# A cross-attention and top-2 expert kernel: other routes through memory for the two batches' expert rows, and score chunks in pairs

**Trace summary.** How to read it: one execution, slowest core, us unless ns; L and a number is a source line. 1 busy time by engine, 2 the same in 40 slices (tenths; PEclk the granted TensorE clock), 3 DMA queues, 4 the chain that set the end, 5 groups by cost and what they waited for, 6 DMA issues and landing times.

```text
span 323.1 us, 5613 instructions
## 1 busy us (share of the span) xinstructions
PE 260.2 (81%) x1810; PEld 234.6 (73%) x1810; DVE 172.7 (53%) x446; ACT 119.4 (37%) x283; POOL 162.4 (50%) x177
## 2 busy tenths in 40 slices
PE   6988897999879997988799978597876767798700
PEld 4866585989768896988689977496776667688600
DVE  3897778265864557476745445573221135453126
ACT  4344424142422421331245484343444324455400
POOL 7659258406382006300737656585666675566500
PEclk9999999899979999999999999987999995999955
DMA  7800101301133001300223422232226623352266
GB/s 235 270 0 3 67 0 39 95 0 37 62 126 103 0 3 34 98 0 2 73 59 124 152 85 83 81 77 73 82 84 215 225 81 97 117 148 83 83 199 207
DMA packets 21772, 29.10 MB, mean 90 GB/s; under 512 B 2921, under 2 KB 18538, under 8 KB 21746
## 3 DMA queue, kind: packets, MB, share of 16 engines
q1 hardware_dynamic: 15218, 14.59, 14.2%
q0 software_dynamic: 4416, 12.06, 12.4%
q10 hardware_dynamic: 2112, 2.10, 2.0%
HBM read 18.52 MB, written 10.22 MB: 89 GB/s over the span
## 4 chain that ended last, share of the span: by engine, by line
PE 63%; DVE 14%; issue 8%; DMA 4%; another core or an unknown queue 4%; ACT 3%; POOL 1%; SPq 1%; DVEq 0%; ACTq 0%; POOLq 0%
PE pV L1028 21%; PE pM L1028 11%; PE pS L1028 9%; PE pG L1028 8%; DVE z_sb L656 4%; PE pS L1291 4%; PE pM L1081 3%; PE pS L1319 3%; DMA yc<-y_dram 2%; DMA prob<-in_wk_t 2%; DVE mx L689 2%; DVE st L647 1%; PE pG L1053 1%; DVE hT_lo L951 1%
## 5 line engine op out<-in xcount | busy, mean ns | idle before, releaser
L457 POOL DMA_INDIRECT y_dram<-y_sb,dst_i x46 | 46.3, 1008 | 41.8 <-ACT y_sb L613 32.8
L449 POOL DMA_INDIRECT xg<-z_dram,src_i x46 | 45.9, 997 | 37.5 <-DVE dst_i L882 24.3
L951 DVE TENSOR_TENSOR hT_lo<-pS,hT_hi 128x256 fp32r<-128x256 f32 x46 | 19.5, 424 | 66.6 <-ACT hT_hi L607 50.8
L1028 PE MATMUL pV<-vb,prob 123*128 123x136 f32 (+1 forms) x320 | 42.7, 285 | 2.2 <-DVE c_sb L703 1.3
L1028 PEld LDWEIGHTS pV<-vb,prob 123*128 123x128 f32 (+1 forms) x320 | 41.2, 196 | 3.9 <-ACT prob L512 2.1
L512 ACT ACTIVATE prob<-pS 123x512 f32<-123x512 f32 (+1 forms) x40 | 23.9, 598 | 50.6 <-PE pS L1028 50.6
L689 DVE TENSOR_REDUCE mx<-pM 128x4 f32<-128x308 f32 x64 | 27.5, 472 | 14.5 <-PE pM L1081 13.9
L1319 PE MATMUL pS<-cst,h_sb 128*128 128x128 f32 x92 | 18.8, 287 | 19.0 <-DVE hT_lo L951 13.8
L613 ACT ACTIVATE y_sb<-pV 128x256 f32<-128x256 f32 x46 | 18.0, 391 | 35.0 <-PE pV L1028 22.6
L600 ACT ACTIVATE h_sb<-pM 128x256 f32<-128x256 f32 x46 | 17.9, 388 | 28.9 <-PE pM L1028 16.0
L359 POOL TENSOR_SCALAR veps<-mv 128x4 f32<-128x4 f32 x8 | 1.9, 237 | 51.9 <-DVE mv L650 51.9
(11 more groups left out here) (183 smaller groups left out, 667.9 us busy)
## 6 DMA issues: line engine op xcount, KB each, us to landing
yc<-y_dram SPq DMA_DIRECT2D x16, 256.0 KB, 4.8
x_sb<-in_x SPq DMA_DIRECT2D x4, 512.0 KB, 7.0
stage<-in_w_in SPq DMA_DIRECT2D x8, 256.0 KB, 2.7
stage<-in_w_out SPq DMA_DIRECT2D x8, 256.0 KB, 2.7
z_dram<-z_sb ACTq DMA_DIRECT2D x4, 512.0 KB, 3.2
out<-x_sb SPq DMA_DIRECT2D x8, 256.0 KB
xg<-z_dram,src_i POOLq DMA_INDIRECT x46
y_dram<-y_sb,dst_i POOLq DMA_INDIRECT x46
```

The costliest lines, as they stand in the source:

```text
L449: pool.indirect_dma_start(out=xg[:, r, :], out_offset=None, in_=z_dram[n], in_offset=bass.IndirectOffsetOnAxis(ap=src_i[:, j:j + 1], axis= ...
L457: pool.indirect_dma_start(out=y_dram[j // NT], out_offset=bass.IndirectOffsetOnAxis(ap=dst_i[:, j:j + 1], axis=0), in_=y_sb[:, r, :], in_o ...
L951: nc.vector.tensor_tensor(hT_lo[:, j % 2, :], pS[:, 1, 0:D], hT_hi[:, j % 2, :].bitcast(F32), ALU.subtract).then_inc(h_lo, 1)
L1028: last = nc.tensor.matmul(out, l, r, start=(n == 0), stop=(n == len(pairs) - 1))
```

**Old kernel.**

| what | before |
|---|---|
| median of 3 runs | 322.92 us (321.31 to 324.77) |
| the profiled execution's own time | 325.18 us |
| its span in the profile | 323.1 us |
| TensorE matmuls busy | 260.2 us (81%) |
| VectorE busy | 172.7 us (53%) |
| GpSimd busy | 162.4 us (50%) |
| ScalarE busy | 119.4 us (37%) |
| mean granted TensorE clock | 0.945 |
| moved by DMA | 29.10 MB |

**Task.**

```python
# x: (2, 1024, 256); ctx: (2, 77, 256); 16 heads of 16; 8 experts, top 2
x = x + tanh(g_xattn) * cross_attention(layernorm(x), ctx)
z = layernorm(x).reshape(2048, 256)
probs = softmax(z @ router_w)
top_p, top_e = top_k(probs, 2)
for each token and each of its two experts e:
    y = gelu(z @ w_in[e] + b_in[e]) @ w_out[e] + b_out[e]
    out[token] += y * top_p
x = x + tanh(g_ffn) * out
```

**Change tried.** Score chunks 0 and 1 use rows 0 to 63 of keys and queries, chunks 3 and 4 rows 64 to 127, chunk 2 all rows; the matmuls of chunks 0 and 3, and of 1 and 4, are issued alternately. The maxima lie in other columns for that. Batch 1's tiles are still gathered; their outputs are stored plainly in slot order and fetched per token by indirect transfers. Batch 2's rows are sent to their slots by 16 indirect transfers, each row with the number of its output row in an extra column, and the tiles are loaded plainly; outputs are scattered by that column. The slot list is made for batch 1 only, the router steps of batch 2 stand earlier, and x has 16 buffers and y eight. A plain copy fills the slots with empty rows beforehand.

```diff
+ROWS = [(0, 64), (0, 64), (0, P), (64, P), (64, P)]
+UNITS = [(0, 3), (1, 4), (2,)]
-XRING = 8
-YRING = 4
+XRING = 16
+LEAD = 17
+YRING = 8
 AFTER = {
-    "project": 1, "z2T_2": 3, "logits_2": 4, "z2T_3": 6, "logits_3": 7, "ranks": 12,
-    "slot_list": 17,
+    "project": 1, "z2T_2": 2, "logits_2": 3, "z2T_3": 6, "logits_3": 7, "ranks": 10,
...
 # SyncE
+            sp.dma_start(slots, a["empty"]).then_inc(s_fill, 16)
+            def load_slots(j):
+                l = j - NT
+                if l == 0:
+                    sp.wait_ge(s_first, 16 * HT)
+                    sp.wait_ge(s_second, 16 * HT)
+                sp.wait_ge(xT_ps, j - XL + 1)
+                if l >= XRING:
+                    sp.wait_ge(dst_ready, l - XRING + 1)
+                sp.dma_start(xg[:, j % XRING, :], slots[l * P:(l + 1) * P, :]).then_inc(s_xl[l % XL], 16)
+            for j in range(NT):
+                sp.wait_ge(y_ready, j + 1)
+                sp.dma_start(y_slots[j * P:(j + 1) * P, :], y_sb[:, j % YRING, :]).then_inc(s_yt[j % YRING], 16)
+                if j == LEAD:
+                    for l in range(BLK):
+                        load_slots(NT + l)
+                elif j > LEAD:
+                    load_slots(NT + BLK + j - LEAD - 1)
+            for j in range(2 * NT + BLK - LEAD - 1, ALL):
+                load_slots(j)
...
 # GpSimd
+            def send(k, t):
+                q = k * HT + t
+                pool.indirect_dma_start(
+                    out=slots, out_offset=bass.IndirectOffsetOnAxis(ap=pos_u[:, 1, q:q + 1], axis=0),
+                    in_=z2p[:, t, :], in_offset=None,
+                ).then_inc((s_first, s_second)[k], 16)
+            def fetch(t, k):
+                q = k * HT + t
+                if q == 0:
+                    for r in range(YRING):
+                        pool.wait_ge(s_yt[r], 16 * len(range(r, NT, YRING)))
+                pool.indirect_dma_start(
+                    out=yc[k][:, t, :], out_offset=None, in_=y_slots,
+                    in_offset=bass.IndirectOffsetOnAxis(ap=pos_u[:, 0, q:q + 1], axis=0),
+                ).then_inc(s_yc[t // 2], 16)
...
-            for j in range(XRING):
+            inv_std(1, 2, var2, rstd2)
+            for j in range(NT):
                 gather(j)
-                if j == 4:
-                    inv_std(1, 2, var2, rstd2)
-            for j in range(ALL):
-                scatter(j)
                 if j == AFTER["inv_std"]:
                     inv_std(1, 3, var2, rstd2)
-                if j + XRING < ALL:
-                    gather(j + XRING)
+            pool.wait_ge(z2_ready, BLOCKS)
+            number_rows(0, 0, HT)
+            pool.wait_ge(row_ready, 1)
+            pool.wait_ge(pos_ready, 2)
+            pool.wait_ge(s_fill, 16)
+            for t in range(HT):
+                send(0, t)
+            pool.wait_ge(s_first, 16 * HT)
+            number_rows(1, 0, HT)
+            pool.wait_ge(row_ready, 2)
+            for t in range(HT):
+                send(1, t)
+            fetch(0, 0)
+            fetch(0, 1)
+            for j in range(NT, ALL):
+                scatter(j)
+                q = j - NT + TOPK
+                if q < Q:
+                    fetch(q // TOPK, q % TOPK)
...
 # TensorE, scores
-                product(pS[0:CLEN[k], n % 2, :],
-                        [(kb_hi[:, kb, h, rows], qT_hi[:, u, :]), (kb_hi[:, kb, h, rows], qT_lo[:, u, :]),
-                         (kb_lo[:, kb, h, rows], qT_hi[:, u, :]),
-                         (sel[:, rows], m_sb[:, h, :])]).then_inc(s_ps, 1)
+                for t, (left, right) in enumerate(terms):
+                    for a, k in enumerate(chunks):
+                        r0, r1 = ROWS[k]
+                        ins = nc.tensor.matmul(pS[0:CLEN[k], (n + a) % 2, :], left[r0:r1, k * CS:k * CS + CLEN[k]],
+                                               right[r0:r1, :], start=(t == 0), stop=(t == len(terms) - 1))
+                        if t == len(terms) - 1:
+                            ins.then_inc(s_ps, 1)
```

More of the change, by code:

```diff
@@ L47 @@
 CLEN = [CS] * (CH - 1) + [HALF - CS * (CH - 1)]
+ROWS = [(0, 64), (0, 64), (0, P), (64, P), (64, P)]
+UNITS = [(0, 3), (1, 4), (2,)]
+ORDER = [k for unit in UNITS for k in unit]
 CHEADS = [(CS * k // KV, (CS * k + CLEN[k] - 1) // KV + 1) for k in range(CH)]
-MROW = 32
+MQ = 96
+MH = 4
+MCOLS = MQ + 2 * MH
 VW = DH + 1
@@ L57 @@
 WORDS = -(-NT // PACK)
-XRING = 8
-YRING = 4
+XRING = 16
+W = D + 1
+XL = 8
+LEAD = 17
+YRING = 8
 EPS = 1e-5
 AFTER = {
-    "project": 1, "z2T_2": 3, "logits_2": 4, "z2T_3": 6, "logits_3": 7, "ranks": 12,
-    "slot_list": 17,
+    "project": 1, "z2T_2": 2, "logits_2": 3, "z2T_3": 6, "logits_3": 7, "ranks": 10,
     "exp": 8,
[L67 to L70, removed]
+    "norm2_2": 0, "residual": 2, "stats2": 3, "take_2": 4, "norm2_3": 5, "softmax_start": 7,
+    "softmax_end": 8, "choose_0": 9, "choose_1": 10, "count": 11, "place": 11, "experts": 12,
+    "inv_std": 7,
 }
@@ L88, in constants @@
         "tok1": p[:, None] + P * np.arange(HT)[None, :] + 1,
-        "idle": PAIRS + 1 + p[:, None] + P * np.arange(NT)[None, :],
+        "out_row": p[:, None] + P * np.arange(Q)[None, :],
         "ones_a": np.broadcast_to(((p == 0) | (p == 32))[:, None], (P, P)),
         "ones_b": np.broadcast_to(((p == 64) | (p == 96))[:, None], (P, P)),
-        "sel": p[:, None] % MROW == np.arange(HALF) // KV,
+        "sel": np.stack([(p[:, None] - MH * h == np.arange(HALF) // KV)
+                         & (np.arange(HALF) // KV < MH)
+                         | (p[:, None] - MQ - MH * h == np.arange(HALF) // KV - MH)
+                         & (np.arange(HALF) // KV >= MH) for h in range(2)], 1),
     }
@@ L100, in constants, with empty_slots @@
     return np.ascontiguousarray(np.concatenate(cols, 1)), place
+def empty_slots():
+    t = np.zeros((NT * P, W), np.float32)
+    t[:, D] = PAIRS + np.arange(NT * P)
+    return t
 def build(nc, a, place):
@@ L157, in build @@
         kT_hi = sb("kT_hi", [P, 2, 2 * KV], F32, early)
[L158 to L162, removed]
+        kT_lo = kT
+        kb_hi, kb_lo = [], []
+        for b in range(BATCH):
+            kb_hi.append(sb(f"kb_hi{b}", [P, 2, HALF], F32R, early))
+            kb_lo.append(sb(f"kb_lo{b}", [P, 2, HALF], F32R, early))
+        sel = sb("sel", [P, 2, HALF], F32R, early)
         qT_hi = sb("qT_hi", [P, 3, BN], F32R, early)
@@ L224, in build @@
         y_sb = mo("y_sb", [P, YRING, D], F32)
-        yc = [mo(f"yc{k}", [P, TILES, D], F32) for k in range(TOPK)]
+        yc = [mo(f"yc{k}", [P, HT, D], F32) for k in range(TOPK)]
         late.close()
@@ L237, in build @@
         pR = [pM, pG]
-        z_dram = [nc.dram_tensor(f"z_dram{n}", [SEQ, D], F32, kind="Internal").ap() for n in range(BATCH)]
-        y_dram = [nc.dram_tensor(f"y_dram{n}", [PAIRS + NT * P, D], F32, kind="Internal").ap()
-                  for n in range(BATCH)]
+        z_dram = nc.dram_tensor("z_dram", [SEQ, D], F32, kind="Internal").ap()
+        slots = nc.dram_tensor("slots", [NT * P, W], F32, kind="Internal").ap()
+        y_slots = nc.dram_tensor("y_slots", [NT * P, D], F32, kind="Internal").ap()
+        y_rows = nc.dram_tensor("y_rows", [PAIRS + NT * P, D], F32, kind="Internal").ap()
         s_x = [sem(f"s_x{b}") for b in range(BLOCKS)]
@@ L248, in build @@
         s_bst = [sem("s_bst0"), sem("s_bst1")]
-        s_zd = [sem(f"s_zd{b}") for b in range(BLOCKS)]
+        s_zd = [sem(f"s_zd{b}") for b in range(BLOCKS // BATCH)]
+        s_fill, s_first, s_second = sem("s_fill"), sem("s_first"), sem("s_second")
+        pos_ready, row_ready, dst_ready = sem("pos_ready"), sem("row_ready"), sem("dst_ready")
         s_xg = [sem(f"s_xg{r}") for r in range(XRING)]
+        s_xl = [sem(f"s_xl{r}") for r in range(XL)]
+        s_yt = [sem(f"s_yt{r}") for r in range(YRING)]
         s_ys = [sem(f"s_ys{r}") for r in range(YRING)]
@@ L281, in build, with z2_rows @@
         out_t = a["out"].rearrange("(b t p) d -> b p t d", p=P, t=2)
-        z_t = [z.rearrange("(b t p) d -> b p t d", p=P, t=BLK) for z in z_dram]
-        y_t = [y[0:PAIRS, :].rearrange("(k b t p) d -> k b p t d", p=P, t=2, k=TOPK) for y in y_dram]
+        z_t = z_dram.rearrange("(b t p) d -> b p t d", p=P, t=BLK)
+        y_t = y_rows[0:PAIRS, :].rearrange("(k b t p) d -> k b p t d", p=P, t=2, k=TOPK)
+        def z2_rows(b):
+            return z2_sb if b < 2 else z2p[:, (b - 2) * BLK:(b - 1) * BLK, 0:D]
         def unit(blk, half):
@@ L332, in _, with store @@
                              w[e].rearrange("(k p) n -> p k n", p=P)).then_inc(s_stage[u % 2], 16)
[L334 to L343, removed]
+            sp.dma_start(slots, a["empty"]).then_inc(s_fill, 16)
[18 more added lines that the diff above has]
+                load_slots(j)
+            def store(u):
+                sp.wait_ge(out_ready, u + 1)
+                sp.dma_start(out_t[u], x_sb[:, 2 * u:2 * u + 2, :]).then_inc(s_out, 16)
+            for u in range(HT // 2):
```

(152 more changed lines are left out.)

163 lines of the change are left out of this document (63 added, 100 removed).

**Estimate beforehand.** The prediction took GpSimd to set the expert tiles' pace before the change and TensorE after it. Its terms, -46 + 8 + 12 + 4 - 9 = -31 us, gave 292 us, range 277 to 307.

**Outcome.** The kernel now needs 8.1% more time.

The kernel with the change takes 351.09 us (median of 10 runs, 347.72 to 354.40) against 323.35 us before (10 runs). That is 28 us slower, where 31 us less had been forecast. Some executions of a kernel fall in a slower state at a lower granted clock, so every ratio in this document compares fast ones alone: here it is 1.0808, with a 95% interval of 1.0754 to 1.0862, and the fast runs of the change have a median of 349.4 us. The profiled execution took 354.11 us, near the upper end of its runs, with a span of 352.3 us.

A forecast was written before the change was run, and what follows sets the result against it.

The forecast's parts named there:

- the term of 46 us: 46 expert tiles: pace passes from GpSimd, about 3.2 us per tile, to TensorE, about 2.2 us; 46 us less.
- the 8 us of projection and router work: Expert stage: projection and router work that hid in GpSimd's waits now costs about 8 us, an estimate.
- The reading behind it: Expert tiles before the change: GpSimd sets the pace; most scatter idle time ends with ScalarE's y write, awaiting four buffers.
- The later first gather: Start of the expert tiles: first gather stands behind the inverse deviations of block 2; 4 us more.
- The 12 us for the gap between the batches: Batch boundary: 16 sends land near 67 us into the stage, TensorE wants tile 23 near 55; about 12 us more.
- 9 us had been counted: Score chunks: 16 pairs overlapping on the array's halves save at most 15 us, of which 9 counted.
- The way to the other side: Paired chunks don't overlap, sends open a 45 us gap, router chain holds VectorE 5 us more: 339 us; slower 0.05.

**Why the prediction was wrong.**

**The main cause.** The change let GpSimd issue its indirect transfers back to back (15 gathers from 182.7 to 201.4 us, two runs of eight sends, then scatter and fetch in turn), and while it does so TensorE's completion signals (the semaphore increments at a matmul's end, which the next engine waits for) reach the other engines up to 16 us late; everything behind them stops. Batch 1, the first 23 expert tiles, alone took 30 us longer: TensorE stood idle there for 29.7 us instead of 11.2 us, and its work took 12 us more, at a mean granted clock of 0.77 instead of 0.95. With the gathers of batch 1 held to six tiles ahead of TensorE, and nothing else changed, the kernel took 340.0 us instead of 351.1; with the 16 sends left out, 337.3 us; with plain loads from SyncE in place of the gathers, 329.6 us; with only 23 spaced scatters left to GpSimd, 301.6 us and not one late signal. Added to the kernel before, 14 such transfers that nothing reads, in a stretch where GpSimd was idle, made it 330.0 us instead of 322.2.

**The step that failed** is the term of 46 us: that GpSimd, with one gather per tile in batch 1 and a scatter and a fetch in batch 2, would drop out, and TensorE would set the pace at 2.2 us per tile instead of 3.2. It counted a transfer at the time it holds GpSimd (about 1.3 us with its gap) and took running ahead into a larger ring to be free. The pace came out at 4.4 us per tile in batch 1 (100.9 us for 23 tiles) and 3.2 us in batch 2 (73.0 us). The layers themselves ran at the predicted cost, 0.83 us each at full clock. With only 23 spaced scatters left to GpSimd, most tiles of batch 2 did follow at the predicted pace, 2.1 us, and the batch took 59.5 us.

The term was too large besides. In that run, without one late signal and with fewer transfers than the change needs, the two batches took 127.4 us against 148.0 us in the kernel before: 21 us less, not 46, and not the 38 that are left after the 8 us of projection and router work set against it. The kernel before shows why (the windows view of its two batches; after the length of the stretch comes TensorE's busy time):

```profile
157.50:228.30 70.80, 59.55 (x477) 57.00 (x478) 36.80 (x117) 34.01 (x89) 44.11 (x46) 0.95 0.31 93
228.30:305.50 77.20, 60.18 (x455) 55.99 (x453) 25.83 (x67) 33.85 (x102) 46.51 (x48) 0.96 0.39 122
```

TensorE was busy for 119.7 of the 148.0 us, 2.6 us per tile, where 2.2 and the 8 us had come to 2.4, and idle for 28.3 us. A faster GpSimd could not give back more than that idle time with the same work at the same clock.

**The reading behind it was incomplete.** GpSimd's idle time before its scatters was put down to ScalarE's write of y and the ring of four buffers. The kernel before also had 40 of TensorE's 353 signals over 1.5 us late, so part of its 3.2 us per tile was probably this delay and not GpSimd's busy time; no run took the delay out of that kernel. The sign was in its chain of waits: 13% of the stretch from 185 to 270 us under "another core or an unknown queue", in a program on one core, and 19% under "issue".

**Terms that held or were mis-sized.** The later first gather was right: 4 us foreseen, 4.3 us measured (158.32 us against 154.06 us). The 8 us for projection and router work were too small: with no late signal at all, batch 1 took 67.9 us, 17 us more than 23 tiles of 2.2 us (8.3 us of it with TensorE idle, and 10 us of the stretch at 1.2 GHz). The 12 us for the gap between the batches did not show as a gap, since batch 1 had become so slow that the sends ended just in time: tile 23 follows tile 22 after 3.4 us (6.4 us with the gathers spread). The 16 sends cost through their bursts instead, 14 us by the run without them.

**The paired chunks.** The overlap worked: a pair takes 1.12 us instead of twice 0.93, which over 16 pairs is 16 x 0.74 = 11.8 us of TensorE's time. The Trainium skill, "TensorEngine Tiling (Array Packing)", section Key Properties, says that different tiles of the array can run matmuls in parallel; the trace agrees, by that 1.12 us. None of it reached the end of the attention, where 9 us had been counted: the last exponential starts at 149.7 us before the change and at 150.1 us after it.

```profile
149.71 0.60 ACT L512 ACTIVATE prob<-pS 124x512 f32<-124x512 f32 x1 [1.49 <-PE pS L1028]
...
150.09 0.60 ACT L609 ACTIVATE prob<-pS 123x512 f32<-123x512 f32 x1 [5.74 <-PE pS L1216]
```

The chain there now shows ScalarE's exponential (0.61 us) and the split of the queries (0.70 and 0.76 us) between TensorE's pieces, and the profile after has three stretches at 1.2 GHz before that exponential, 13.6 us together, against two of 3.4 us before. In the one profile without such a stretch (only scatters left to GpSimd) the last exponential starts at 145.6 us, 4 us earlier than before the change; but the kernel before had its own 6.8 us at the lower clock. In the five other profiles with the pairs each us at that clock goes with 0.3 to 0.4 us of delay (152.1 us after 17.1 us of it, for one). An estimate from these: at full clock the kernel before would come to about 147 us, and the pairs bring 1 to 2 us of the 9. No run took the pairs back alone, so this part is read from traces and not isolated.

**The way to the other side** that the prediction named, pairs that don't overlap and a gap of 45 us between the batches, did not happen; the time ended on that side, by another road.

**What stays open.** The runs show that indirect transfers from GpSimd, close together, hold back TensorE's signals, and that plain loads of the same size from SyncE do not. Plain loads also came with rows in plain order, and that was not separated; the transfers added to the kernel before are the cleaner sign. Which part of the chip does the holding was not shown, nor whether plain transfers issued by GpSimd would do the same: that was not tried.

**What to carry to other kernels.**

Count indirect transfers from GpSimd not only by the time they hold that engine, but by how closely they follow one another while TensorE works: spread them over the tiles (a tighter run-ahead limit was worth 9 to 11 us here), or give to SyncE whatever can be a plain load. A deeper ring that lets GpSimd run ahead can therefore make a kernel slower. When a chain of waits on one core names an unknown queue, set the end of the matmul beside the record of its semaphore before you look for a missing dependency.

**What the runs showed of the hardware that was not expected.**

- TensorE's completion signals came up to 16.2 us after the matmul's modelled end while GpSimd issued indirect transfers of 128 rows every 1.25 us; ScalarE's never came over 0.4 us late. The records of the transfers' own landings stand 2.3 to 4.3 us behind their starts.
- The delay builds up. The first eight gathers (158.3 to 168.3 us) left no signal over 1.5 us late, the sends from 229.3 us a first one (4.1 us) at 236.6 us, the burst in the attention after 11 us. It can start sooner: with the gathers spread, a first one (1.8 us) came 5 us into seven calls in a row. Scatters every 2.1 us left none.
- The Trainium skill, "DMA: Bandwidth & Descriptors", section Issuing engines are not separate DMA queues, says that starting transfers from several engines at once only saves the sequencer's time to start them, which is usually small. No run here tests that by itself: plain loads on SyncE in place of GpSimd's gathers took 21 us off, but they changed the kind of transfer and the row order with the engine.
- Matmuls of 64 rows and 512 columns on the two halves of the array overlap almost fully at full clock: eight in 1.12 us, where four over all rows took 0.93 us.
